# A two-layer decoder kernel on eight cores: a new order of its queues before the experts, three expert pairs split ahead instead of five, joined VectorE steps, fewer dummy matmuls

## The chip, the cores and the metric

The kernel runs on the 8 cores of one Trainium2 chip, each core on its own four of 32 sequences, with no exchange between them. The metric is the device time of the slowest core in microseconds.

## The reference, cut to what matters

Two pre-norm decoder layers on x (32 x 64 x 256), each with attention, cross-attention to a context (32 x 64 x 64) and a feed-forward part, each part added to x. The change touches layer 0 and the fillers of layer 1.

```python
x = x + _L0_attn_ref(_layernorm(x), Wq, Wk, Wv, Wp)     # 16 heads, ternary weights, activations quantized
x = x + _L0_xattn_ref(_layernorm(x), ctx, ctx)          # 32 query heads, 8 key/value heads
x = x + _L0_ffn_ref(_layernorm(x), ...)                 # 64 experts, top 8, and a shared one
x = x + _L1_attn_ref(...); x = x + _L1_xattn_ref(...); x = x + _L1_ffn_ref(...)
```

In the layer 0 attention `act_quant(t)` is `round(t * 127 / max|t|) * max|t| / 127` per row or head, with max|t| clipped at 1e-5, and `bit_linear(x, W)` uses W rounded to -s, 0 or s with s = mean|W|. Queries, keys, values, probabilities, the attention's result and its projection are all quantized so. The latent cross-attention of layer 1 multiplies four weight tensors per head; the kernel folds them into two matrices (`A_w`, `N_w`) while layer 0 runs.

## The kernel before, in words

Each core holds 2 tiles (u = 0, 1) of 128 tokens. The instructions of each engine stand in a queue written out by hand, a list of calls such as `scores(1, 0)` (tile 1, layer 0), and an engine takes its list strictly in order; semaphores connect the lists. TensorE makes products and transposes, ScalarE copies out of PSUM and exponentials, VectorE maxima, subtractions, quantization and LayerNorm statistics, GpSimd some elementwise steps.

**Layer 0 up to the experts.** For each tile: LayerNorm, quantize, transpose, q/k product and v product with ternary weights (`attention_qk`, `attention_v`; the weights come from `weight_sums` on TensorE, then `thresholds` and `ternary(m)` on VectorE, m = 0 to 3 for q, k, v and output), `quantize_qk` and `quantize_v`, `scores`, `attention_less_max`, `attention_exp`, `quantize_probs` (GpSimd), `attention_probs_T`, `attention_attend`, `probs_sums` and `probs_scales` (L1675 to L1678), `quantize_y` (L1683 to L1695), `dequantize_y` (GpSimd), `yT`, `project_out`, `quantize_out` (L1701 to L1713), LayerNorm, `cross_query` (L1562), `query_T`, `cross_scores` (L511), and so on through the cross-attention to `moe_xT`, `logits` and the routing.

**The folds.** Between these calls stand 8 pieces of the weight fold, each of four steps g, t, a, n (`fold_g_piece(m)` on TensorE, `fold_g_copy(m)` on ScalarE, and so on), with a dependency of each on the one before. Their weights are loaded in two halves by DMA; `fold_n_piece` (L379) needs woT, the last of a half.

**The context keys.** `cross_keys(u)` exists twice: on ScalarE, 8 copies for one half of the keys, and on GpSimd, one tensor_tensor of 128x1024 (L1438) for the other half, into the buffer `kq` in which the attention's probabilities were.

**The experts.** 66 experts (64, the shared one and an empty one) are 33 pairs p. SyncE loads pair p into one of 6 stages; the load waits until pair p - 6 has been split. `split_hi(p)` (ScalarE, part of L939) writes the high float16 part of the weights into a ring, `split_lo(p)` (VectorE, L1578) the low part. The first five pairs have places in the ring that the fold's weights don't use, so their splits may go before the folds are done. The first 25 pairs run jointly for both tiles in a loop: TensorE does `expert_in(p + 2)` (L662), `routing_in(p + 2)`, `expert_out(p)` (L689), ScalarE Silu, `split_hi(p + AHEAD)` and a rounding, VectorE two products and `split_lo(p + AHEAD)`. `AHEAD` is 5. The other 8 pairs run in units of one tile, between the end of layer 0 and the start of layer 1.

**Dummy matmuls.** `keep_warm(n, bank)` (L335) issues n matmuls of 128x512 on constants into a bank that nobody reads; 54 of them are issued.

The TensorE list of the stretch around 29 us, as it was:

```python
            fold_a_piece(1)
            keep_warm(3, 6)
            fold_n_piece(0)
            scores(1, 0)
            attention_probs_T(0, 0)
```

and ScalarE's around the first expert split:

```python
            fold_n_copy(2)
            split_hi(0)
            fold_g_copy(4)
            yT(1, 0)
            split_hi(1)
```

Of the kernel before, what the change touches and what calls it, by code (L numbers as in the profile page):

```python
# [20 lines left out]
P = 128  # L21
SEQ = 64
D = 256
# [19 lines left out]
AHEAD = 5  # L43
# [46 lines left out]
STATS = (("bn", 6), ("am", 1), ("sc", 1), ("dq", 1), ("c3", 3), ("e3", 3), ("cq", 3), ("mx", 48), ("t", 48),  # L90
# [4 lines left out]
class Chain:  # L95
# [10 lines left out]
    def mine(self, who):  # L106
        self.dve.wait_ge(self.sem, self.last[who])

# [28 lines left out]
def build(nc, x_in, ctx_in, consts, maskb, picks, l0w, router, experts, wproj, wout, wqrT, wkrT, wkcqT, wq,  # L137
          wkckv, woT, ffn_w, ffn_scale, down_scale, out):
    with ExitStack() as ctx:
        def sb(name, shape, dt=F32):  # L140
            return ctx.enter_context(nc.sbuf_tensor(name, shape, dt))
# [54 lines left out]
        dq3 = cst[:, C_DQ:C_DQ + 48].rearrange("p (a h) -> p a h", a=3)[:, :, 0]  # L196
# [8 lines left out]
        wabs = wsum[:, 4:8]  # L205
        wup = wsum[:, 8:12]
        wlow = wsum[:, 12:16]
        wq3 = wsum[:, 16:19]
        weps = wsum[:, 19:20]
        A_w = sb("A_w", [P, DC, 1024])  # L210
# [112 lines left out]
        def _(pe):  # L323
# [265 lines left out]
            attention_probs_T(1, 1)
            attention_attend(1, 0)  # L590
            fold_n_piece(2)
            attention_attend(1, 1)
            yT(0, 0)
            fold_t_piece(3)
            project_out(0, 0, ternp)
            fold_g_piece(4)
            keep_warm(1, 6)
            yT(1, 0)
            fold_a_piece(3)
            project_out(1, 0, ternp)  # L600
# [4 lines left out]
            fold_g_piece(5)  # L605
            fold_a_piece(4)
            query_T(0, 0)
            fold_n_piece(4)
# [3 lines left out]
            cross_scores(1, 0)  # L612
            cross_probs_T(0, 0, 0)
            cross_probs_T(0, 0, 1)
            fold_g_piece(6)
            cross_attend(0, 0, 0)
            cross_scores(0, 1)
            cross_probs_T(1, 0, 0)
            fold_a_piece(5)
            cross_probs_T(1, 0, 1)  # L620
            cross_attend(0, 0, 1)
            cross_probs_T(0, 1, 0)
            cross_scores(1, 1)
            cross_probs_T(0, 1, 1)
            cross_attend(0, 1, 0)
            cross_attend(1, 0, 0)
            cross_attend(0, 1, 1)
            cross_attend(1, 0, 1)
            cross_probs_T(1, 1, 0)
            cross_probs_T(1, 1, 1)  # L630
            fold_n_piece(5)
            cross_attend(1, 1, 0)
# [12 lines left out]
            keep_warm(1, 6)  # L645
# [1462 lines left out]
```

## Time and profile before

| what | us |
|---|---|
| median of 3 runs (lowest to highest) | 206.32 (206.12 to 206.44) |
| the profiled execution | 206.16 |
| span of its slowest core, 5 | 204.4 |
| spans of cores 0 to 7 | 203.1, 204.3, 200.7, 200.2, 201.3, 204.4, 202.9, 200.2 |
| TensorE, VectorE, ScalarE, GpSimd busy (core 5) | 191.6, 165.5, 133.5, 75.4 |

The span runs from a core's first to its last instruction; about 1.8 us of the profiled execution's time lie around it. In the rows, a line such as `29.05 1.12 PE L379 MATMUL ...` gives start and duration in us, engine, line of the kernel and shapes; what stands in brackets at its end is how long the engine was idle before and what ended the wait.

### The profile page before, as it was taken

To read this page: it belongs to the slowest core of one execution; us is meant where nothing else is said; L and a number is where in the kernel's file an instruction comes from. 1 tells how busy PE (TensorE), PEld (TensorE's weight loads), DVE (VectorE), ACT (ScalarE), POOL (GpSimd) and SP (SyncE) were. 2 spreads that over 40 slices of the span, in tenths; PEclk is the share of its full clock that TensorE was granted. 3 is DMA by queue.
4 is the path that set the end of the run, shared out by engine and by line. 5 is a ranking of instruction groups with operands and counts; after the bars stand their busy time and mean duration, and the time that the engine had idled before them with its cause. 6 is when DMAs were issued, how large, how long until landed. Compare 5 with 4: busy or idle time off the path is not lost.

```text
span 204.4 us, 5090 instructions; the slowest of 8 cores (200.2 to 204.4 us)
## 1 busy us (share of the span) xinstructions
PE 191.6 (94%) x1869; PEld 153.0 (75%) x1869; DVE 165.5 (81%) x397; ACT 133.5 (65%) x339; POOL 75.4 (37%) x112
## 2 busy tenths in 40 slices
PE   5689979999999988999999999999999999999993
PEld 2245837887577866988888888999857778888881
DVE  0979886997788797959788778987987899898954
ACT  2299966754575676888887788956763523483481
POOL 3302543732242227734444533453610201553262
PEclk9999988999999999999999999999999999999998
DMA  5999999950034056994899985000000000000001
GB/s 123 235 208 388 202 194 348 344 180 13 0 105 155 2 153 175 315 339 139 309 262 285 314 290 162 0 3 3 0 0 5 0 3 2 0 3 0 0 3 51
DMA packets 9432, 27.15 MB, mean 133 GB/s; under 512 B 1216, under 2 KB 2048, under 8 KB 8704
## 3 DMA queue, kind: packets, MB, share of 16 engines
q1 hardware_dynamic: 9120, 26.60, 44.3%
q10 hardware_dynamic: 288, 0.23, 0.5%
q8 instruction: 15, 0.25, 0.5%
q14 instruction: 9, 0.07, 0.1%
HBM read 26.56 MB, written 0.26 MB: 131 GB/s over the span
## 4 chain that ended last, share of the span: by engine, by line
PE 69%; DVE 11%; DMA 11%; SPq 3%; POOL 2%; issue 2%; ACT 1%; POOLq 0%
PE PS L662 15%; DMA wreg<-woT_dram 11%; PE PS L689 8%; PE PS L326 6%; PE PS L736 5%; PE PS L369 3%; PE PS L813 3%; PE PS L360 3%; PE PS L747 3%; PE PS L379 2%; PE PS L349 2%; PE PS L758 2%; PE PS L511 2%; PE PS L527 2%; DVE wreg L1843 2%; PE PS L454 2%
## 5 line engine op out<-in xcount | busy, mean ns | idle before, releaser
L662 PE MATMUL PS<-xT_hi,wreg 128*128 128x256 f16 x200 | 36.7, 273 | 0.5 <-issue 0.5
L1578 DVE SCALAR_TENSOR_TENSOR wreg<-stage,wreg 128x768 f16<-128x768 f32 x33 | 32.3, 981 | 0.4 <-ACT wreg L939 0.4
L1484 POOL TENSOR_TENSOR hid<-hid 128x256 f16<-128x256 f32 x25 | 21.8, 871 | 27.0 <-ACT hid L939 27.0
L939 ACT ACTIVATE wreg<-stage 128x768 f16<-128x768 f32 x33 | 27.5, 836 | 0.7 <-DMA stage<-experts_dram 0.6
L662 PE MATMUL PS<-xT_lo,wreg 128*128 128x256 f16 x100 | 27.3, 273 | 0.0
L1394 POOL TENSOR_TENSOR rstds<-rstds,nhalf 128x1 f32<-128x1 f32 x12 | 8.1, 675 | 42.0 <-DVE rstds L1558 41.8
L939 ACT ACTIVATE hid<-hid 128x128 f16<-128x128 f32 (+1 forms) x53 | 17.9, 358 | 6.4 <-DVE hid L1861 5.2
L662 PEld LDWEIGHTS PS<-xT_hi,wreg 128*128 128x128 f16 x200 | 19.6, 98 | 3.2 <-ACT A_w L939 1.0
L689 PE MATMUL PS<-wreg,hid 128*128 128x256 f16 x150 | 20.6, 273 | 0.3 <-POOL hid L1484 0.3
L335 PE MATMUL PS<-ones 128*128 128x512 bf16 x54 | 16.8, 410 | 2.4 <-POOL values L1389 2.4
L1856 DVE SCALAR_TENSOR_TENSOR hid<-PS,hid 128x256 f32<-128x256 f32 x25 | 10.5, 421 | 8.4 <-ACT hid L1197 8.2
L689 PEld LDWEIGHTS PS<-wreg,hid 128*128 128x128 f16 x150 | 14.4, 98 | 2.3 <-POOL hid L1484 0.6
L1566 DVE TENSOR_REDUCE st<-PS 128x8 f32<-128x512 f32 x16 | 11.0, 685 | 4.2 <-PE PS L454 3.0
L939 ACT ACTIVATE opT<-PS 128x256 f32<-128x256 f32 (+1 forms) x16 | 6.5, 409 | 11.4 <-PE PS L326 11.2
L736 PE MATMUL PS<-xT_hi,wreg 128*128 128x128 f16 x128 | 12.5, 219 | 0.0
L326 PEld LDWEIGHTS PS<-cst,E 128*128 128x128 f32 x68 | 7.4, 142 | 6.5 <-issue 4.5
L326 PE MATMUL PS<-cst,E 128*128 128x128 f32 x68 | 10.4, 281 | 2.1 <-ACT E L939 2.0
L736 PE MATMUL PS<-xT_lo,wreg 128*128 128x128 f16 x64 | 11.5, 219 | 0.0
L1568 DVE TENSOR_TENSOR E<-PS,st 128x512 f32<-128x512 f32 x16 | 11.1, 692 | 0.5
L1861 DVE TENSOR_TENSOR hid<-PS,hid 128x256 f32<-128x256 f32 x25 | 10.6, 424 | 0.9
L959 ACT ACTIVATE PT<-PS 128x512 f32<-128x512 f32 x12 | 6.8, 596 | 6.5 <-PE PS L326 6.5
L335 PEld LDWEIGHTS PS<-ones 128*128 128x128 bf16 x54 | 5.7, 113 | 7.0 <-POOL values L1389 2.4
(225 smaller groups left out, 489.1 us busy)
## 6 DMA issues: line engine op xcount, KB each, us to landing
stage<-experts_dram SPq DMA_DIRECT2D x33, 384.0 KB, 5.4
wreg<-ffn_w_dram SPq DMA_DIRECT2D x6, 384.0 KB, 5.8
wreg<-wq_dram SPq DMA_DIRECT2D x2, 1024.0 KB, 21.3
wreg<-woT_dram SPq DMA_DIRECT2D x2, 1024.0 KB, 25.5
wreg<-wkcqT_dram SPq DMA_DIRECT2D x2, 768.0 KB, 19.9
wreg<-l0w_dram SPq DMA_DIRECT2D x4, 256.0 KB, 8.9
kq<-picks_dram SPq DMA_DIRECT2D x2, 512.0 KB, 5.3
wreg<-wqrT_dram SPq DMA_DIRECT2D x2, 384.0 KB, 12.6
```

The costliest lines, as they stand in the source:

```text
L326: last = pe.transpose(dst[:, k * P:(k + 1) * P], src, ident)
L335: pe.matmul(PS[:, bank, 0:512], ones[:, 0:64].bitcast(BF16), rep(ones[:].bitcast(BF16), 2), start=True, stop=True)
L662: last = pe.matmul(ps_gu[s][:, TOK * h:TOK * h + TOK], w16[:, w + off:w + off + P], xT[:, c], start=(k == 0), stop=(k == 5))
L689: last = pe.matmul(acc[u], h[s][:, u * P:u * P + P], w16[:, w + off:w + off + D], start=(p == 0 and k == 0), stop=False, skip_group_check= ...
L736: last = pe.matmul(PS[:, bank, P * h:P * h + P], w16[:, w + off:w + off + P], xT[:, c, toks], start=(e == 0), stop=(e == 5))
L939: return act.activation(o, i, ACT.Copy, **kw)
L1484: pool.tensor_tensor(b_lo[p % 2], b_h[p % 2], b_hi[p % 2], ALU.subtract).then_inc(S.h_lo, 1)
L1566: o.step((u, h), dve.tensor_reduce(half(T[u].rmax, h), g16(half(psW[u], h), SEQ), AX.X, ALU.max))
L1568: dve.tensor_tensor(g16(half(E[u], h), SEQ), g16(half(psW[u], h), SEQ), b3(half(T[u].rmax, h), SEQ), ALU.subtract).then_inc(sub_done, 1)
L1578: dve.scalar_tensor_tensor(w16[:, w + WCOLS:w + 2 * WCOLS], stage[:, p % STAGES], WSCALE, w16[:, w:w + WCOLS], ALU.mult, ALU.subtract).the ...
L1856: o.step(s, dve.scalar_tensor_tensor(b_a[s], ps_gu[p % GU][:, TOK:2 * TOK], 1.0 / WSCALE, b_sg[s], ALU.mult, ALU.mult))
L1861: dve.tensor_tensor(b_h[s], ps_rw[s], b_a[s], ALU.mult).then_inc(S.h32, 1)
```

## The change

- `AHEAD = 5` becomes `SPLIT_FIRST, SPLIT_AGAIN = 3, (8, 16)`: pairs 0 to 2 are split before the loop, iteration p splits pair p + 3, and iterations 8 and 16 split one more, so that the loop ends as before with pairs 0 to 29 split.
- `thresholds` is one scalar_tensor_tensor for all three values instead of three tensor_scalars, with three constants set by memsets at the start.
- The scales of the heads are computed for both tiles at once (`head_scales()`, 3 steps instead of 8 and `query_scales`); the factor of the queries moves into ScalarE's copy in `qkT` as a scale.
- The lists of all four engines between the first LayerNorm and the experts are put in another order: the v products directly behind the q/k products; `ternary(2)` ahead of `quantize_qk` and `ternary(3)` ahead of the softmax; on ScalarE `cross_keys(0)` first and `cross_keys(1)` after `attention_copy(1, 1)`, `split_hi(0)` behind `yT(1, 0)`; on GpSimd `mask_bias` ahead of `quantize_probs` and both `cross_keys` behind `dequantize_y(1)`; on VectorE the three splits at other places; both `routing_T` behind `expert_in(1)`.
- `keep_warm` calls: 18 matmuls taken out and 8 put in before the experts, 4 taken out in layer 1, so 40 instead of 54 by the calls.

```diff
-AHEAD = 5
+SPLIT_FIRST, SPLIT_AGAIN = 3, (8, 16)
+def ahead(p):
+    return SPLIT_FIRST + p + 1 + sum(p >= q for q in SPLIT_AGAIN)
...
 TensorE
             weight_sums(0, 2, 0)
             attention_xT(0)
-            keep_warm(1, 6)
             attention_xT(1)
             keep_warm(4, 6)
             weight_sums(2, 3, 1)
+            keep_warm(1, 6)
+            attention_qk(0)
+            attention_qk(1)
+            fold_g_piece(0)
+            attention_v(0)
+            attention_v(1)
             keep_warm(2, 6)
-            attention_qk(0)
-            fold_g_piece(0)
-            attention_qk(1)
-            keep_warm(7, 6)
-            fold_t_piece(0)
-            keep_warm(1, 6)
             fold_g_piece(1)
             keep_warm(1, 6)
+            fold_t_piece(0)
             qkT(0, 0)
+            keep_warm(6, 6)
+            fold_a_piece(0)
+            keep_warm(1, 6)
+            qkT(1, 0)
             weight_sums(3, 4, 2)
+            fold_t_piece(1)
+            scores(0, 0)
             keep_warm(2, 6)
-            fold_a_piece(0)
-            attention_v(0)
-            attention_v(1)
-            fold_t_piece(1)
-            qkT(1, 0)
-            scores(0, 0)
             fold_a_piece(1)
-            keep_warm(3, 6)
             fold_n_piece(0)
             scores(1, 0)
+            fold_g_piece(2)
             attention_probs_T(0, 0)
...
             moe_xT(0, 0)
-            keep_warm(1, 6)
             fold_g_piece(7)
-            keep_warm(1, 6)
             fold_a_piece(6)
-            keep_warm(1, 6)
+            fold_n_piece(6)
+            moe_xT(1, 0)
             logits(0)
-            keep_warm(1, 6)
-            moe_xT(1, 0)
             fold_t_piece(7)
-            keep_warm(1, 6)
             logits(1)
-            fold_n_piece(6)
+            fold_n_piece(7)
             fold_a_piece(7)
-            fold_n_piece(7)
...
             expert_in(0)
+            expert_in(1)
             routing_T(0)
-            expert_in(1)
             routing_T(1)
...
             causal_xT(1)
-            keep_warm(2, 4)
+            keep_warm(1, 4)
             causal_qk(1)
...
             causal_attend(1, 0)
+            causal_attend(1, 1)
             keep_warm(1, 4)
-            causal_attend(1, 1)
-            keep_warm(2, 4)
             query_T(0, 1)
-            keep_warm(1, 4)
             yT(1, 1)
...
 ScalarE
             attention_copy(1, 0)
             attention_copy(1, 1)
+            fold_g_copy(3)
+            cross_keys(1)
+            yT(0, 0)
+            fold_n_copy(2)
             fold_a_copy(2)
+            yT(1, 0)
             fold_t_copy(3)
+            fold_g_copy(4)
             split_hi(0)
             fold_a_copy(3)
...
-                split_hi(p + AHEAD)
+                for q in range(ahead(p - 1), ahead(p)):
+                    split_hi(q)
...
 GpSimd
             keys(1, 0)
+            mask_bias()
             quantize_probs(0, 0)
             quantize_probs(0, 1)
-            cross_keys(0)
-            mask_bias()
             quantize_probs(1, 0)
             quantize_probs(1, 1)
             dequantize_y(0)
+            dequantize_y(1)
+            cross_keys(0)
             cross_keys(1)
-            dequantize_y(1)
             rsqrt(0, S.x_var, 1, S.x_rstd)
...
 VectorE
+            for k, scale in enumerate((0.5, -0.5, 1.0)):
+                o.step("thirds", dve.memset(thirds[:, k:k + 1], scale / (D * D)))
...
-                dve.tensor_scalar(wup[:, lo:hi], ps, 0.5 / (D * D), 0.5 * EPS, ALU.mult, ALU.max)
-                dve.tensor_scalar(wlow[:, lo:hi], ps, -0.5 / (D * D), -0.5 * EPS, ALU.mult, ALU.min)
-                o.step("w", dve.tensor_scalar(wabs[:, lo:hi], ps, 1.0 / (D * D), EPS, ALU.mult, ALU.max))
+                o.mine("thirds")
+                o.step("w", dve.scalar_tensor_tensor(wsum3[:, lo:hi], b3(ps, 3), EPS * D * D, rep(thirds[:], hi - lo), ALU.max, ALU.mult))
...
-            query_scales()
-            head_scales(1)
-            head_scales(0)
+            head_scales()
+            ternary(2)
             quantize_qk(0)
             quantize_qk(1)
-            ternary(2)
+            quantize_v(0)
+            quantize_v(1)
             thresholds(3, 4, 3)
             out_scale()
-            quantize_v(0)
-            quantize_v(1)
+            ternary(3)
             attention_less_max(0, 0)
             attention_less_max(0, 1)
             probs_sums(0, 0)
             attention_less_max(1, 0)
             attention_less_max(1, 1)
             probs_sums(0, 1)
+            probs_scales(0)
+            probs_sums(1, 1)
+            quantize_y(0)
             probs_sums(1, 0)
-            probs_scales(0)
-            quantize_y(0)
-            ternary(3)
-            probs_sums(1, 1)
             probs_scales(1)
             quantize_y(1)
             quantize_out(0)
```

## Rows read from the trace of the kernel before

**Rows 1.** The cores: span and mean granted clock, cores 1 and 5.
```profile
core 1: 204.3 us, clock 1.000
...
core 5: 204.4 us, clock 0.989
```

**Rows 2.** Timeline, ScalarE near 42 us (start, us, instruction): core 1, 5, 7.
```profile
44.07 0.84 ACT L939 ACTIVATE wreg<-stage 128x768 f16<-128x768 f32 x1 [2.44 <-DMA stage<-experts_dram]
45.09 0.37 ACT L939 ACTIVATE opT<-PS 128x256 f32<-128x256 f32 x1
...
43.76 0.84 ACT L939 ACTIVATE wreg<-stage 128x768 f16<-128x768 f32 x1 [0.62 <-DMA stage<-experts_dram]
...
39.95 0.84 ACT L939 ACTIVATE wreg<-stage 128x768 f16<-128x768 f32 x1 [0.99 <-DMA stage<-experts_dram]
```

**Rows 3.** Timeline, TensorE, first expert matmul: core 1, core 7.
```profile
75.86 0.27 PE L662 MATMUL PS<-xT_hi,wreg 128*128 128x256 f16 x1 [0.53 <-issue]
...
71.74 0.27 PE L662 MATMUL PS<-xT_hi,wreg 128*128 128x256 f16 x1 [0.53 <-issue]
```

**Rows 4.** Timeline, TensorE, `fold_n_piece(0)`: core 5, core 1.
```profile
29.05 1.12 PE L379 MATMUL PS<-wreg 128*64 128x256 f32 x4 [1.49 <-DMA wreg<-woT_dram]
...
29.11 0.65 PE L379 MATMUL PS<-wreg 128*64 128x256 f32 x4 [1.22 <-DMA wreg<-woT_dram]
```

**Rows 5.** Windows: from:to, length, PE, PEld, DVE, ACT, POOL busy, PEclk, DMA.
```profile
30.20:32.10 1.90, 1.90 (x17) 0.81 (x18) 0.00 (x0) 1.18 (x3) 0.62 (x1) 0.50 0.94 262
...
29.10:30.70 1.60, 1.59 (x20) 0.75 (x20) 1.21 (x2) 0.89 (x3) 0.62 (x1) 1.00 1.14 197
...
82.00:128.00 46.00, 46.00 (x426) 41.27 (x424) 38.16 (x68) 38.97 (x93) 21.03 (x25) 1.00 0.83 266
```

**Rows 6.** Timeline, VectorE: six rows of core 1, one of core 5.
```profile
35.08 0.40 DVE L1683 TENSOR_REDUCE st<-PS 128x16 f32<-128x256 f32 x1
...
41.99 0.29 DVE L1695 TENSOR_SCALAR E<-E 128x256 f32<-128x256 f32 x1
42.20 0.41 DVE L1701 TENSOR_REDUCE st<-PS 128x1 f32<-128x256 f32 x1
...
43.69 0.35 DVE L1711 TENSOR_SCALAR E<-E,st 128x256 f32<-128x256 f32 x1
...
46.74 0.43 DVE L1701 TENSOR_REDUCE st<-PS 128x1 f32<-128x256 f32 x1 [1.37 <-PE PS L496]
...
48.97 0.41 DVE L1562 TENSOR_SCALAR xn<-x,moment,rstds 128x256 f32<-128x256 f32 x1
...
36.58 0.40 DVE L1683 TENSOR_REDUCE st<-PS 128x16 f32<-128x256 f32 x1
```

**Rows 7.** Timeline, core 1: GpSimd's second `cross_keys`, VectorE's L1675 and L1690.
```profile
38.49 1.91 POOL L1438 TENSOR_TENSOR kq<-xT_lo,cst 128x1024 f32<-128x1024 f32 x1 [0.40 <-PE PS L326]
...
34.66 0.22 DVE L1675 TENSOR_SCALAR st<-st 128x16 f32<-128x16 f32 x1
...
36.06 0.49 DVE L1690 TENSOR_TENSOR st<-st 128x16 f32<-128x16 f32 x1
...
39.34 1.09 DVE L1675 TENSOR_SCALAR st<-st 128x16 f32<-128x16 f32 x1
...
41.41 0.11 DVE L1690 TENSOR_TENSOR st<-st 128x16 f32<-128x16 f32 x1
```

**Rows 8.** Timeline, ScalarE, core 5: eight copies of `cross_keys(1)`.
```profile
22.81 2.43 ACT L939 ACTIVATE fw<-xT_lo,cst 128x128 f32<-128x128 f32 x8
```

**Rows 9.** Timeline, TensorE: `cross_scores(0, 0)` on core 1; layer 1 on core 5.
```profile
51.26 1.09 PE L511 MATMUL PS<-fw,opT 64*64 64x512 f32 x8
...
163.19 0.61 PE L335 MATMUL PS<-ones 128*128 128x512 bf16 x2
164.01 0.44 PE L326 MATMUL PS<-cst,xn 128*128 128x128 f32 x2 [0.22 <-DVE xn L1562]
```

**Rows 10.** The page, part 5: the splits of VectorE (count, busy, mean ns).
```profile
L1578 DVE SCALAR_TENSOR_TENSOR wreg<-stage,wreg 128x768 f16<-128x768 f32 x33 | 32.3, 981 | 0.4 <-ACT wreg L939 0.4
```

More of the change, by code:

```diff
@@ L204, in build @@
         wmag = wsum[:, 0:4]
[L205 to L208, printed above, removed]
+        wsum3 = wsum[:, 4:16].rearrange("p (m k) -> p m k", k=3)
+        wup, wlow, wabs = [wsum3[:, :, k] for k in range(3)]
         weps = wsum[:, 19:20]
+        thirds = sb("thirds", [P, 3])
+        head_st = sb("head_st", [P, TILES * 7])
+        am2 = head_st[:, 0:TILES]
+        c3, e3 = [head_st[:, lo:lo + TILES * 3].rearrange("p (u a) -> p u a", a=3) for lo in (TILES, TILES * 4)]
         A_w = sb("A_w", [P, DC, 1024])
@@ L605, in _ @@
             fold_g_piece(5)
+            query_T(0, 0)
             fold_a_piece(4)
-            query_T(0, 0)
-            fold_n_piece(4)
             cross_scores(0, 0)
@@ L612, in _ @@
             cross_scores(1, 0)
+            fold_n_piece(4)
             cross_probs_T(0, 0, 0)
+            fold_a_piece(5)
             cross_probs_T(0, 0, 1)
+            cross_probs_T(1, 0, 0)
+            cross_probs_T(1, 0, 1)
+            cross_scores(0, 1)
             fold_g_piece(6)
+            cross_scores(1, 1)
             cross_attend(0, 0, 0)
[L617 to L620, printed above, removed]
+            cross_probs_T(0, 1, 0)
+            cross_probs_T(0, 1, 1)
             cross_attend(0, 0, 1)
-            cross_probs_T(0, 1, 0)
-            cross_scores(1, 1)
-            cross_probs_T(0, 1, 1)
+            cross_probs_T(1, 1, 0)
             cross_attend(0, 1, 0)
+            cross_attend(0, 1, 1)
             cross_attend(1, 0, 0)
-            cross_attend(0, 1, 1)
             cross_attend(1, 0, 1)
-            cross_probs_T(1, 1, 0)
             cross_probs_T(1, 1, 1)
+            cross_attend(1, 1, 0)
             fold_n_piece(5)
-            cross_attend(1, 1, 0)
             cross_attend(1, 1, 1)
@@ L1053, in qkT @@
                 n = TILES * layer + u + 1
-                opT_copy(u, S.a_qkT_ps, n, S.a_qkT, 4)
+                act.wait_ge(S.a_qkT_ps, n)
+                copy(opT[u].rearrange("p c q -> p (c q)"), psW[u][:, 0:4 * P], scale=HD ** -0.25).then_inc(S.a_qkT, 1)
                 act.wait_ge(S.a_qkT, n)
@@ L1157, in _ @@
             query_T(1, 0)
+            split_hi(1)
+            fold_t_copy(5)
             cross_copy(0, 0)
+            cross_copy(1, 0)
             fold_n_copy(4)
@@ L1161, in _ @@
             cross_exp(0, 0, 1)
-            fold_t_copy(5)
-            fold_g_copy(6)
-            cross_copy(1, 0)
             cross_exp(1, 0, 0)
+            cross_exp(1, 0, 1)
             cross_copy(0, 1)
-            cross_exp(1, 0, 1)
-            split_hi(3)
+            split_hi(2)
             cross_exp(0, 1, 0)
@@ L1171, in _ @@
             cross_copy(1, 1)
+            fold_g_copy(6)
             cross_exp(1, 1, 0)
             cross_exp(1, 1, 1)
+            fold_a_copy(5)
             fold_n_copy(5)
-            fold_a_copy(5)
-            split_hi(4)
             fold_t_copy(6)
@@ L1461, in _ @@
             keys(1, 0)
+            mask_bias()
             quantize_probs(0, 0)
             quantize_probs(0, 1)
-            cross_keys(0)
-            mask_bias()
             quantize_probs(1, 0)
@@ L1468, in _ @@
             dequantize_y(0)
+            dequantize_y(1)
+            cross_keys(0)
             cross_keys(1)
-            dequantize_y(1)
             rsqrt(0, S.x_var, 1, S.x_rstd)
@@ L1605, in quantize_x @@
                 o.mine(u)
-                o.step(u, dve.tensor_reduce(T[u].am, xn[u], AX.X, ALU.max, apply_absolute_value=True))
+                o.step(u, dve.tensor_reduce(am2[:, u:u + 1], xn[u], AX.X, ALU.max, apply_absolute_value=True))
                 o.mine(u)
-                o.step(u, dve.tensor_scalar(T[u].am, T[u].am, EPS, 1.0 / 127.0, ALU.max, ALU.mult))
+                o.step(u, dve.tensor_scalar(am2[:, u:u + 1], am2[:, u:u + 1], EPS, 1.0 / 127.0, ALU.max, ALU.mult))
                 o.mine(u)
-                o.step(u, dve.reciprocal(T[u].sc, T[u].am))
+                o.step(u, dve.reciprocal(T[u].sc, am2[:, u:u + 1]))
                 o.mine(u)
@@ L1861, in _ @@
                 dve.tensor_tensor(b_h[s], ps_rw[s], b_a[s], ALU.mult).then_inc(S.h32, 1)
-                split_lo(p + AHEAD)
+                for q in range(ahead(p - 1), ahead(p)):
+                    split_lo(q)
             def unit_h(k):
```

108 lines of the change are left out of this document (45 added, 63 removed).

## The prediction

> **What bounds the kernel now.** I read the cores first. The two slowest, 1 and 5, have equal spans although core 5 shows a lower mean clock [rows 1]; what the clock took on core 5 must have been given back. The stage timeline of ScalarE says where: the first expert split, `split_hi(0)`, waits for the DMA of expert pair 0 on seven of the eight cores (three are shown), and the copy of `yT(1, 0)` stands behind it in ScalarE's queue [rows 2]. From the start of that split to the first expert matmul it is 75.86 - 44.07 = 31.8 us on core 1 and 71.74 - 39.95 = 31.8 us on core 7 [rows 2, 3]. So layer 0 ends where the landing of pair 0 puts it (slow cores near 44, fast ones near 40), and what follows the first expert matmul takes about 128.5 us on all of them.
>
> An earlier transfer holds the slow cores too. `fold_n_piece(0)` waits on TensorE for the first half of woT, which lands near 29.1 on cores 0, 1, 5 and 6 (two are shown), and `scores(1, 0)` is queued behind it. Core 5 stood 1.49 us there, core 1 only 1.22 us [rows 4]. After it core 5 had a granted clock of 0.50 (the 1.2 GHz level) until 32.1, core 1 had 1.00 (2.4 GHz) [rows 5]. That put core 5's first `quantize_y` at 36.58 instead of 35.08, 1.5 us late [rows 6]; core 1 then lost the same time at pair 0, where `project_out(1, 0)` came late and VectorE stood 1.37 us ahead of `quantize_out(1)` [rows 6]. The expert stage is TensorE's: 46.00 busy of 46 us, VectorE 38.16, ScalarE 38.97 [rows 5].
>
> **The change, part by part, on core 1's times.**
>
> Ahead of 29.1 us. Fewer small VectorE steps (thresholds in one, head scales of both tiles together), v products straight after qk, ternary(2) and ternary(3) earlier. All of this ends at `fold_n_piece(0)`, still waiting for woT at 29.1: worth 0 on the slow cores. No cover is lost either: TensorE arrives there near 27.1 by my walk through the queues. But three dummy matmuls went from just ahead of it (one dummy is 0.2 to 0.3 us, from two in 0.61 [rows 9]; the trace counts 54 in all, the diff leaves 40), so it will stand about 2 us.
>
> From 29.1 to `quantize_y(1)`. VectorE's row of steps up to the first `quantize_y` has the same number of reductions and subtractions, and its two `probs_scales` now meet GpSimd's `quantize_probs`, which came forward: I put the start at 36.1 against 35.08. After that it is shorter: ternary(3) (about 1.4 us) is gone from between, and so is the 0.9 us that L1675 lost to GpSimd. L1695 of tile 1 ended at 41.99 + 0.29 = 42.3 [rows 6]; I get 40.2. Gain 2.1 us.
>
> GpSimd. Both `cross_keys` now stand behind `dequantize_y(1)`. The trace shows what one does to VectorE: L1438 runs 38.49 to 40.40, and L1675, begun at 39.34, ends at 40.43 with 1.09 us instead of 0.22; L1690, with two inputs in SBUF, took 0.49 beside GpSimd work and 0.11 without [rows 7]. In the new order GpSimd is at it from 40.9 to 44.6 (0.65 + 1.91 + 1.85 behind 40.2). `quantize_out(0)` starts near 41.4, since ScalarE now makes `cross_keys(1)`, 2.43 us of eight copies [rows 8], ahead of the copy of `yT(0, 0)`. Its L1711 comes 1.49 us after its start (43.69 - 42.20 on core 1), at 42.9, just behind the start of the second `cross_keys`; L1711 and L1713 then go at 44.6. Neither was seen beside GpSimd work: lower bound 0, upper the whole 1.7 us; I take the upper one, as L1675 is the nearest row. The Trainium skill (SBUF — State Buffer, "Who interferes with whom") says that a float32 tensor_scalar within SBUF can lock the port pair it shares with GpSimd, and that a two-input step contends with GpSimd reads; the two rows of L1675 and L1690 agree. By it the hold is the same 1.7 us for L1713 even if L1711 slips in between, and without it the forecast would be 1.0 us lower. From L1711 to the second `quantize_out` it is 1.6 us: 46.2 instead of 46.74. So 2.1 us have become 0.5.
>
> ScalarE. `split_hi(0)` now follows the copies of `yT(1, 0)`, t3 and g4, which are done by 43.8; the landing at 44.0 delays only fold copies that have 1 us to spare. The anchor of the old kernel is gone. Splits 3 and 4 go to the expert loop: two more among 25, at 0.98 us of VectorE each [rows 10], against 8 us spare there [rows 5]; pair p + 2 is split before `expert_out(p - 1)` is through, and the ring keeps its six stages of lead. Cost 0; were the cover gone, under 2 us.
>
> TensorE to the experts. `cross_scores(0, 0)` began at 51.26 [rows 9]; `cross_query(0)` was ready at 49.4 (48.97 + 0.41) [rows 6] and TensorE, not it, was late. Now fold n4 is moved behind, and TensorE waits for `cross_query(0)`, ready at 48.8: then query_T 0.3 and a4 0.85, cross_scores at 50.0. Gain 1.25. From there TensorE was never idle, 24.6 us to the first expert matmul. Five dummies leave (-1.1), n4 enters (+0.6), `moe_xT(1, 0)` now waits about 0.35 for its LayerNorm: 24.5, against 24.6. Both `routing_T` behind `expert_in(1)` push the first Silu by one copy, +0.15. Sum without a clock drop: -1.25 - 0.1 + 0.15 = -1.2.
>
> The clock. A wait of 1.49 us dropped it, one of 1.22 did not [rows 4, 5]. Now all four slow cores stand about 2 us, and 0.5 us more shortly before. I expect a drop on at least one. Its price is bounded by 0 (it comes too late) and 1.5 us [rows 6]; 0.7 to 1.5 taken. Nothing absorbs it any more, as pair 0's landing no longer sets the end; it eats the 1.2.
>
> Layer 1. Four dummies go. In its first gap TensorE waits anyway for a ScalarE copy; around 163 us `query_T(0, 1)` starts at 164.01 when xn lands [rows 9], dummies or not. Worth 0.
>
> **Sum.** Profiled execution 206.16 us: span 204.4 and 1.8 around it; the median of the runs is 0.16 above. -1.2 + 0.7 to 1.5 gives -0.5 to +0.3; middle -0.1, so 206.2 by the median.
>
> **Rivals.**
> 1. No costly drop (core 1 took 1.22 us unharmed; against: the wait grows by half). 206.3 - 1.2 = 205.1. Chance 0.20.
> 2. VectorE isn't held at L1711 and L1713 (GpSimd slower to start, or these steps go beside it; for: L1670 is not held in the same stretch). Then 1.0 less: 205.3 with the drop, 204.2 without. Chance 0.15.
> 3. Slower: layer 1 drops the clock too. Without its dummies TensorE stands some 0.1 + 0.7 + 0.35 us between 162.3 and 164.9, against 0.5 before. It decides if that is enough on one of the late cores; then `latent_queries` and `project_out(1, 1)` run at 1.2 GHz, price as at 29 us, +1.5: 207.7 with the likeliest case. Chance 0.15.
> 4. The change does nothing: pair 0's landing still sets the end, because the fold copies behind `split_hi(0)` are late after all: 206.3, inside the likeliest case.
>
> **Numbers.** Likeliest case (drop, VectorE held) 0.45, own range 205.8 to 206.7; rivals 1 to 3 as given; 0.05 unforeseen, slower. This kernel's measurement tells 0.2% (0.4 us) from no change. Faster: rivals 1 and 2 nearly whole, and a quarter of the likeliest, 0.44. Slower: rival 3, the rest, and a quarter of the likeliest, 0.30. Same 0.26. The range reaches down past rival 1 to 204.6 and up to 207.4.
>
> **What would show it.** The first expert matmul near 76 on a core with 0.5 clock after 29, near 74.7 without; `scores(1, 0)` at 29.7 on slow cores; L1711 or L1713 of tile 0 near 1.5 us or longer, ending with L1438; `split_hi(0)` with hardly a wait and nothing of the end depending on it; the fast cores (3, 7) later than before, near 73, so that spans draw together; the expert loop at its old pace. I am wrong if TensorE reaches `fold_n_piece(0)` late enough to keep its clock, if VectorE runs free beside GpSimd, or if the reordered queues make stalls between 50 and 66 us that my walk has not.

## The result, and the profile after

The changed kernel takes 219.08 us, median of 4 runs (218.26 to 219.26); the kernel before 206.38 beside it. The ratio is 1.061, 95% interval 1.054 to 1.067. A fifth run of it, not in that median, took 221.55, and one of the four of the kernel before 213.80. The forecast was 206.2, range 204.6 to 207.4. What is called a low core below is one whose mean granted clock over a run is under 0.98; ratios with an interval compare the faster runs of each kernel, and six runs of 229 to 240 us (the kernel before and four experiments), in which several cores of one die stood under 0.90 at once, are left out of the ranges and counts, though not of the medians.

The cores, span and mean granted clock, answer to [rows 1]:

```profile
core 0: 202.3 us, clock 1.000
core 1: 202.8 us, clock 0.983
core 2: 201.3 us, clock 0.995
...
core 6: 216.1 us, clock 0.909
core 7: 217.3 us, clock 0.914
```

Six cores end between 201.3 and 202.9, ahead of the 204.4 of the kernel before. Two end 13 to 14 us later, and their clock says why. In the other runs one to three cores end that late, and other ones: 12 of 40 cores in 5 runs were low. In the kernel before, measured beside the experiments, 42 of 784 cores were (32 of 98 runs). Twelve of those 98 runs took 215.7 to 222.8 us, with one or two cores at a mean clock of 0.91 to 0.94: a long stay at the low level is in the kernel before too, and the change makes a rare thing the rule.

TensorE's timeline around `fold_n_piece(0)` (now L384), cores 7 and 1, answers to [rows 4]:

```profile
26.43 0.65 PE L384 MATMUL PS<-wreg 128*64 128x256 f32 x4
27.01 1.11 PE L459 MATMUL PS<-kq,opT 64*64 64x256 f32 x16
29.44 0.86 PE L354 MATMUL PS<-wreg 64*96 64x64 f32 x8 [1.33 <-ACT N_w L935]
...
34.85 1.97 PE L365 MATMUL PS<-hid,wreg 96*128 96x64 f32 x8
...
24.90 0.65 PE L384 MATMUL PS<-wreg 128*64 128x256 f32 x4
25.48 1.11 PE L459 MATMUL PS<-kq,opT 64*64 64x256 f32 x16
27.93 0.86 PE L354 MATMUL PS<-wreg 64*96 64x64 f32 x8 [1.34 <-ACT N_w L935]
```

`fold_n_piece(0)` waits for no DMA on any core of this run. The wait stands two steps behind it: `fold_g_piece(2)` (L354) waits 1.33 us for `fold_n_copy(0)` (N_w). On the other cores it is 0.8 to 1.3. Behind it the same eight products of L365 take 1.97 us on core 7; on core 0, at full clock, they take 1.10. VectorE and ScalarE of core 1 show who made the copy late:

```profile
23.54 1.19 DVE L1596 TENSOR_SCALAR proj<-wreg,wsum 128x512 f32<-128x512 f32 x1
24.77 0.75 DVE L1598 SCALAR_TENSOR_TENSOR proj<-wreg,wsum,proj 128x512 f32<-128x512 f32 x1
25.44 0.68 DVE L1562 TENSOR_REDUCE st<-PS 128x8 f32<-128x512 f32 x1
26.16 0.69 DVE L1564 TENSOR_TENSOR E<-PS,st 128x512 f32<-128x512 f32 x1
...
26.88 0.63 ACT L951 ACTIVATE E<-E 128x512 f32<-128x512 f32 x1 [1.84 <-DVE E L1564]
27.42 0.36 ACT L935 ACTIVATE N_w<-PS 128x256 f32<-128x256 f32 x1
```

The first two are `ternary(3)`, moved ahead of the softmax. It puts the first `attention_less_max` at 25.44, so ScalarE stands 1.84 us ahead of `attention_exp(0, 0)`, with `fold_n_copy(0)` queued behind it.

The clock of core 1, then of core 7, in windows (from:to, length, PE, PEld, DVE, ACT, POOL busy, PEclk, DMA, GB/s), answers to [rows 5]:

```profile
28.00:29.00 1.00, 1.00 (x11) 0.93 (x12) 1.00 (x3) 0.80 (x2) 0.30 (x2) 1.00 0.96 213
29.00:30.00 1.00, 1.00 (x6) 0.61 (x5) 0.97 (x2) 0.74 (x3) 0.53 (x1) 0.50 1.15 246
33.00:34.00 1.00, 1.00 (x11) 1.00 (x10) 0.93 (x4) 0.00 (x0) 0.25 (x1) 1.00 1.07 436
...
31.00:32.00 1.00, 0.90 (x4) 0.71 (x4) 1.00 (x2) 0.52 (x1) 0.05 (x1) 0.50 0.97 401
60.00:64.00 4.00, 4.00 (x19) 2.27 (x19) 0.80 (x2) 0.64 (x3) 0.00 (x0) 0.50 0.00 0
68.00:70.00 2.00, 2.00 (x18) 1.78 (x17) 1.97 (x4) 1.47 (x3) 1.04 (x1) 0.90 0.00 0
```

Core 1 falls to 0.50 at 29 us and is back at 33. Core 7 falls at 31 us and comes back at 68: 37 us at the 1.2 GHz level, with TensorE busy all the time from 32 us on. Both have the same queue, and both stood 1.3 us; why the one was back after 4 us and the other was not, no run shows. The first expert matmul, core 2 (no such drop) and core 7, answers to [rows 3]:

```profile
72.55 0.28 PE L660 MATMUL PS<-xT_hi,wreg 128*128 128x256 f16 x1 [0.48 <-ACT A_w L935]
...
88.66 0.28 PE L660 MATMUL PS<-xT_hi,wreg 128*128 128x256 f16 x1 [0.47 <-ACT A_w L935]
```

From `fold_n_piece(0)` to there it is 46.4 us on core 2 (from 26.16), 47.8 on core 1 and 62.2 on core 7. So a drop that comes back costs 1.4 us, one that stays costs 15.8. What follows takes 128.6 to 128.8 us on both (201.3 - 72.55, 217.3 - 88.66), as before.

### The profile page after: what moved, and what is told of

The parts are those of the page before. It is cut to its first block, busy times and chain, and to the rows that moved or that the text cites. A ratio compares the mean times of both kernels' runs of the same rounds, so it can differ in the third digit from the quotient of the medians.

```text
span 217.3 us, 5055 instructions; the slowest of 8 cores (201.3 to 217.3 us)
## 1 busy us (share of the span) xinstructions
PE 204.7 (94%) x1855; PEld 164.3 (76%) x1855; DVE 163.3 (75%) x388; ACT 133.1 (61%) x339; POOL 75.6 (35%) x112
## 4 chain that ended last, share of the span: by engine, by line
PE 70%; DVE 16%; issue 4%; DMA 4%; POOL 3%; ACT 1%; SPq 0%; POOLq 0%; DVEq 0%; ACTq 0%
PE PS L660 15%; PE PS L687 7%; PE PS L331 6%; PE PS L734 5%; PE PS L365 4%; DMA wreg<-l0w_dram 4%; PE PS L374 4%; PE PS L354 3%; PE PS L516 3%; PE PS L384 3%; PE PS L811 3%; PE PS L745 2%; PE PS L481 2%; PE PS L756 2%; PE PS L532 2%
## 5 line engine op out<-in xcount | busy, mean ns | idle before, releaser
L1480 POOL TENSOR_TENSOR hid<-hid 128x256 f16<-128x256 f32 x25 | 22.8, 910 | 26.6 <-ACT hid L935 26.6
L1574 DVE SCALAR_TENSOR_TENSOR wreg<-stage,wreg 128x768 f16<-128x768 f32 x33 | 31.6, 964 | 0.4 <-ACT wreg L935 0.4
L1390 POOL TENSOR_TENSOR rstds<-rstds,nhalf 128x1 f32<-128x1 f32 x12 | 8.7, 727 | 43.9 <-DVE rstds L1554 43.9
L340 PE MATMUL PS<-ones 128*128 128x512 bf16 x40 | 13.7, 458 | 2.4 <-POOL values L1385 2.4
L374 PEld LDWEIGHTS PS<-hid,wreg 128*128 128x128 f32 x64 | 10.5, 245 | 1.8 <-issue 1.4
L365 PEld LDWEIGHTS PS<-hid,wreg 96*128 96x128 f32 x64 | 11.5, 262 | 0.4
L365 PE MATMUL PS<-hid,wreg 96*128 96x64 f32 x64 | 11.6, 344 | 0.0
L354 PEld LDWEIGHTS PS<-wreg 64*96 64x96 f32 x64 | 7.8, 202 | 4.8 <-issue 4.8
```

What stands on the lines that cost most here:

```text
L340: pe.matmul(PS[:, bank, 0:512], ones[:, 0:64].bitcast(BF16), rep(ones[:].bitcast(BF16), 2), start=True, stop=True)
L354: last = pe.matmul(ps_g[:, k:k + 64], staged["wqrT"][:, 2 * m + j, 96 * c:96 * c + 96], staged["wkrT"][:, 2 * m + j], start=True, stop=True)
L365: last = pe.matmul(ps_ft[:, 64 * j:64 * j + 64], staged["wkcqT"][:, 2 * m + j, P * c:P * c + P], fold_g[:, (2 * j + c) * 64:(2 * j + c) * ...
L374: last = pe.matmul(ps_a[:, P * c + 64 * j:P * c + 64 * j + 64], staged["wq"][:, 2 * m + j, P * c:P * c + P], fold_t[:, 64 * j:64 * j + 64] ...
L1480: pool.tensor_tensor(b_lo[p % 2], b_h[p % 2], b_hi[p % 2], ALU.subtract).then_inc(S.h_lo, 1)
L1574: dve.scalar_tensor_tensor(w16[:, w + WCOLS:w + 2 * WCOLS], stage[:, p % STAGES], WSCALE, w16[:, w:w + WCOLS], ALU.mult, ALU.subtract).the ...
```

## The experiments

Medians in us, the range of the runs in brackets; "beside" is the kernel before on the same chip, run in turns with it.

| kernel | time | beside | runs with a low core |
|---|---|---|---|
| e1_fill | 211.44 (207.14 to 212.81) | 207.12 | 3 of 4 |
| e2_before_less3 | 207.36 (205.14 to 221.10) | 207.12 | 3 of 9 |
| e3_copy_first | 219.61 (219.19 to 220.04) | 207.12 | 4 of 4 |
| e4_burst_later | 212.31 (211.10 to 213.35) | 207.12 | 4 of 4 |
| e5_fill_all | 210.34 (205.91 to 210.71) | 206.23 | 4 of 6 |
| e6_ternary_back | 209.31 (208.46 to 213.58) | 206.23 | 4 of 4 |
| e7_before_ternary_first | 218.65 (216.78 to 221.35) | 206.23 | 4 of 4 (27 of 32 cores) |
| e8_small_steps | 209.96 (206.16 to 214.47) | 206.23 | 2 of 4 |
| e9_guarded | 210.96 (209.52 to 211.86) | 205.95 | 6 of 6 |
| e10_before_eight | 205.38 (203.54 to 213.02) | 205.95 | 1 of 12 |
| e11_split_anchor | 212.94 (205.69 to 215.24) | 205.95 | 3 of 4 |
| e12_before_minus14 | 211.56 (206.25 to 215.42) | 205.95 | 3 of 4 |
| e13_guarded_five | 206.62 (205.09 to 207.61) | 206.87 | 0 of 10 |
| e14_before_small_eight | 205.82 (204.38 to 210.83) | 206.87 | 2 of 11 |
| e15_ternary_first_filled | 206.85 (205.27 to 207.70) | 206.87 | 0 of 10 |
| e16_guarded_more | 206.65 (205.84 to 207.82) | 206.87 | 0 of 12 |
| e17_waits_five | 206.28 (205.61 to 213.37) | 206.41 | 1 of 12 |
| e18_before_eight_two | 206.53 (204.42 to 212.25) | 206.41 | 1 of 11 |

**e7, e15: one line makes it.** In the kernel before, VectorE:

```diff
             quantize_v(1)
+            ternary(3)
             attention_less_max(0, 0)
...
             quantize_y(0)
-            ternary(3)
```

> The kernel before with the same line moved the other way: ternary(3) ahead of the softmax, nothing else changed, all dummies in place. Theory E: TensorE then waits 1 to 2 us ahead of the first attention_probs_T near 28 us, one or more cores drop there and stay at 0.50 for 30 us and more: 214 to 220. Rival C (the new order behind the wait is needed to keep the clock low): a drop comes back after 3 us, 206.5 to 208.

TensorE of core 0:

```profile
30.67 0.66 PE L326 MATMUL PS<-cst,kq 128*128 128x128 f32 x4 [2.04 <-POOL kq L1408]
31.25 0.89 PE L349 MATMUL PS<-wreg 64*96 64x64 f32 x8
...
33.40 1.97 PE L360 MATMUL PS<-hid,wreg 96*128 96x64 f32 x8
```

With every dummy matmul in place, this line alone takes the old kernel from 206.2 to 218.7. In the profile six of eight cores fell between 30 and 34 us; one came back at 45, the others between 55 and 58. Cores 2 and 4 had the same 2.04 us and kept 1.00. Then the same with the wait filled, `keep_warm(9, 6)` between `scores(1, 0)` and `attention_probs_T(0, 0)`:

> The kernel before with ternary(3) moved ahead of the softmax, and nine dummies in the wait of 2.04 us that this makes ahead of the first attention_probs_T. Theory E: the wait, not the later softmax, is what dropped five to seven cores to 0.50 for 20 us in the kernel without the nine (217 to 221). Filled, most cores keep their clock: 206 to 210, spans of undisturbed cores 201 to 204 plus at most 0.3. Rival: the stretch behind it is too thin by itself; four or more cores again at 213 to 216.

```profile
28.36 2.12 PE L335 MATMUL PS<-ones 128*128 128x512 bf16 x9
30.47 0.65 PE L326 MATMUL PS<-cst,kq 128*128 128x128 f32 x4
```

These are rows of core 3. The softmax is as late as in e7, the wait is gone, and no core of 80 was low; core 0 even stood 1.44 us for woT and kept 1.00. So the late softmax and the small products behind it don't lose the clock by themselves here. The nine dummies end the idle time and add dense work at once, and e4 below shows that dense work acts by itself; which of the two saved the clock, e15 doesn't tell.

**e6: the line taken out of the change.** `ternary(3)` behind `quantize_y(0)` again, all else as changed.

> The changed kernel with one line moved: ternary(3), 1.9 us of VectorE, goes back from ahead of the softmax to behind quantize_y(0). The first attention_less_max, and with it the first exponential and the fold_n_copy(0) behind it, come 1.9 us earlier. Theory E: the wait of 1.3 us ahead of fold_g_piece(2) is made by this move alone; it goes (under 0.3 us left), no core stays at 0.50 past 35 us, and the time is 205 to 208, short drops at the other waits remaining. Rival: TensorE reaches fold_n_piece(0) as before and the copy is late for another reason (the wait stays over 0.8 us), 216 to 219.

The wait at `fold_g_piece(2)` and the drops at 30 us went. Seven cores fell between 45 and 49 us instead, at a wait of 1.54 us ahead of `query_T(0, 0)` that had been 0.5 to 0.6, and came back between 51 and 57 (core 0 shown). Core 6 stood 1.15 us three steps earlier and 0.16 here, and kept 1.00.

```profile
46.31 0.69 PE L331 MATMUL PS<-cst,xn 128*128 128x128 f32 x2 [1.54 <-DVE xn L1558]
46.80 1.81 PE L374 MATMUL PS<-hid,wreg 128*128 128x64 f32 x8
```

`ternary(3)`, 1.9 us of VectorE, now stands between the two `quantize_y`, and what follows comes that much later for TensorE. The line makes a wait at either place. The time was 209.3, above what I gave.

**e1, e3, e5: the waits of the changed kernel.** e1 puts `keep_warm(5, 6)` ahead of `fold_g_piece(2)`; e3 puts `fold_n_copy(0)` ahead of `attention_exp(0, 0)` on ScalarE; e5 has e1's five, two more ahead of `fold_a_piece(1)`, three ahead of `query_T(0, 0)`, one between the two `attention_xT` and layer 1's four.

> The changed kernel with five dummy matmuls put into TensorE's wait of 1.3 us ahead of fold_g_piece(2). Theory A: this wait, behind scores(1, 0), is what drops the clock, and a core that drops there can stay at 0.50 until about 68 us; with TensorE kept at work no core shows 0.50 between 30 and 68 us, all spans lie at 201 to 203.5, and the time is 204 to 205.5, ratio to the kernel before 0.990 to 0.996. Rival B: the whole stretch up to 40 us is too thin of work in the new order, wherever the dummies stand, or the drop comes from outside the core; then one to three cores are again at 216 to 217.5 and the time stays at 218 to 219.

> The changed kernel with fold_n_copy(0) ahead of attention_exp(0, 0) in ScalarE's list, so that fold_g_piece(2) finds its input. The wait is then split: none ahead of fold_g_piece(2), about 0.9 us ahead of the first attention_probs_T, whose probabilities come no earlier. Theory A: the length of the single wait counts; 0.9 instead of 1.3 us keeps the clock on all cores, 204 to 205.5. If what counts is how much TensorE works in the whole stretch from 26 to 30 us, nothing is won, since the idle time is moved and not filled: one to three cores at 216 to 217.5, time 216 to 219.

> The changed kernel with dummy matmuls in all the waits that the two traces show near a drop: 5 ahead of fold_g_piece(2), 4 instead of 2 ahead of fold_a_piece(1), 3 ahead of query_T(0, 0), 1 between the two attention_xT, and layer 1's four put back. Theory A2: a drop needs no single long wait; several of 0.5 to 0.8 us close together do it (with the one place filled, cores dropped at 14, 26 and 48 us). With all filled no core shows 0.50 for longer than 2 us, spans 201 to 203.5, time 204 to 205.5, and it is the fastest so far. Rival B: the new order keeps TensorE on small float32 work and drops come whatever is filled: still one or two cores at 207 to 210 in each run, time 208 to 212.

e1: no core over 210.6 any more, but in its profile cores fell at 12 to 13 us (three, behind waits of 1.4 to 1.7 near 11 us, on cores whose first weights came late), at 27 us (one, behind 0.54 and 0.83) and at 48 to 49 us (two, at 0.60). e3: the wait was only moved, and one to three cores stayed low as before (core 1, low from 32 to 70 us):

```profile
30.28 0.66 PE L331 MATMUL PS<-cst,kq 128*128 128x128 f32 x4 [0.86 <-POOL kq L1404]
31.60 0.66 PE L331 MATMUL PS<-cst,kq 128*128 128x128 f32 x4 [0.66 <-POOL kq L1404]
```

So it is not one wait's length: 0.86 and 0.66 with 0.66 of work between them were enough on this core. Cores 0, 3, 6 and 7 had the same pair and kept 1.00. e5: none of eight cores fell in the profile, but four of six runs had a core at 208.3 to 208.9 with a mean clock near 0.967. Rival B was right about the time; where it came from was still hidden.

**e9, e13, e16: a drop without a wait.** e9 is e6 with five dummies ahead of `fold_n_piece(0)`, six ahead of `query_T(0, 0)`, two more ahead of `fold_a_piece(1)`, one between the two `attention_xT`, and layer 1's four.

> The changed kernel with ternary(3) back behind quantize_y(0) and dummy matmuls in the waits that are left: 4 instead of 2 ahead of fold_a_piece(1), 5 ahead of fold_n_piece(0) (a late woT), 6 ahead of query_T(0, 0) (where the kernel with ternary(3) alone put back stood 1.54 us and dropped on six cores), 1 between the two attention_xT, layer 1's four put back. Theory A2 and E together: no core drops for more than 3 us, spans 200.5 to 203, time 203 to 205, the most even of all kernels here. Rival: in every other run one core still shows 0.967 or less and 208 us; then something that no wait in the profile shows drops it, time 206 to 210.

Every run had exactly one core at 207.4 to 210.1. The profile caught it, core 2:

```profile
68.00:69.00 1.00, 1.00 (x12) 0.93 (x10) 0.82 (x4) 0.85 (x3) 0.30 (x1) 1.00 0.18 57
69.00:70.00 1.00, 1.00 (x7) 0.88 (x8) 0.58 (x2) 0.06 (x1) 0.26 (x1) 0.53 0.03 8
```

From 60 to 69 us TensorE is busy to the last hundredth, and at 69 the clock falls, to come back at 83, 4 us into the expert matmuls. The other seven cores did the same work at 1.00. This is where the change had taken five single dummies out between `moe_xT(0, 0)` and `logits(1)`. e13 puts them back, e16 adds four more around 38 to 52 us.

> The guarded kernel with the five single dummy matmuls between moe_xT(0, 0) and logits(1) put back where the change took them out. Theory F: in that stretch TensorE has no gap, but its work is small float32 products that do not hold the clock; one core in nearly every run of the guarded kernel fell there at 69 us and came back at 83, 7 us (0.967 and 207.4 to 210.1). With the five in place no core shows 0.967: spans 201 to 204, time 204 to 206, against 209.5 to 211.9. Rival: the drop at 69 us has nothing to do with them; still one core at 208 to 210 in most runs.

> The guarded kernel with the five put back and four more dummies: two ahead of project_out(0, 0) (a wait of 0.45 us), one behind yT(1, 0), one ahead of cross_scores(1, 0), where cores of two other kernels fell at 42 to 46 us. Theory F: single dummies in a gapless stretch hold the clock, they cost 0.2 us each where TensorE is the bound, and take away the drops that are left: no core under 0.98 in any run, time 204.5 to 206 with the smallest spread. If the kernel with the five alone shows no drops either, this one is 0.4 to 0.6 us slower than it.

No low core in 10 and in 12 runs. The five cost about a microsecond (the first expert matmul from 72.7 to 74.0 in e9, 73.8 to 75.4 in e13), and take away the 7 us of the low core: 206.62 instead of 210.96. Without drops both are still a little behind the faster runs of the kernel before: ratio 1.007 (1.003 to 1.011) for e13 and 1.012 (1.008 to 1.016) for e16, whose median is that of e13. That the five hold the clock is shown (one core low in each of 6 runs against none in 22); that small products lose it is argued from where the drop lay, as seven cores did them without one.

**e4: what brings the clock back.** `keep_warm(10, 6)` ahead of `project_out(0, 0)`, nothing done about the wait.

> The changed kernel with ten dummy matmuls of 128x512 put ahead of project_out(0, 0), near 39 us on a core at full clock and near 44 us on one at 0.50; the wait at 27 us stays. Theory D: a core stays at 0.50 because what TensorE does from 31 to 67 us (small float32 products and transposes) does not bring the clock back although it is busy without a gap, while dense bfloat16 columns do. Then the dropped cores return to 1.00 during or just behind the ten dummies and end near 208 to 211 instead of 216 to 217.5; the others lose 10 x 0.22 less the 0.44 they wait there, 1.7 us, to 203 to 204.5; time 209 to 213. Rival: how long a core stays at 0.50 is fixed by something else (a time, another core), then the dropped cores end at 219 to 221 and the time is 220 to 223.

Core 3, low since 31 us: the ten dummies, and the windows around them.

```profile
44.14 4.47 PE L340 MATMUL PS<-ones 128*128 128x512 bf16 x10
48.40 1.18 PE L501 MATMUL PS<-proj,opT 128*128 128x256 f32 x4
```

```profile
47.00:48.00 1.00, 1.00 (x4) 0.32 (x3) 0.00 (x0) 0.00 (x0) 0.40 (x1) 0.50 0.00 0
48.00:49.00 1.00, 1.00 (x5) 0.86 (x4) 0.00 (x0) 0.00 (x0) 0.00 (x0) 0.65 0.00 0
49.00:50.00 1.00, 1.00 (x9) 0.95 (x8) 0.39 (x1) 0.00 (x0) 0.00 (x0) 1.00 0.00 0
```

The clock returned at 48 us, on core 7, the other low one, too; in the profile of the changed kernel it took until 68. The core ended at 210.2, not 217, and in four runs none ended behind 211.3. A short drop needs no such help: core 6 of this profile fell at 28 us and was back at 33, ahead of its ten.

**e2, e12: the dummies alone, old order.** e2 takes out the three ahead of `fold_n_piece(0)`, e12 all fourteen that the change took net: one between the two `attention_xT`, those three, one ahead of `yT(1, 0)`, the five and layer 1's four.

> The kernel before with only the three dummy matmuls ahead of fold_n_piece(0) taken out; nothing else is changed. TensorE's wait there grows by 0.7 us on every core, to 1.3 to 2.2 us on the cores with a late woT. Theory A (a wait of more than about 1.3 us near 28 us drops the clock, and the order behind it does not matter): one or more cores stay at 0.50 for 30 us and more, time 214 to 220. Rival C: only the new order behind the wait keeps a core at 0.50; in the old order the clock comes back after 3 us as on core 5 of the kernel before, and the time is 206.3 to 207.5.

> The kernel before in its own order with 14 dummy matmuls taken out at the places where the change took them: one between the two attention_xT, three ahead of fold_n_piece(0), one ahead of yT(1, 0), five between moe_xT and logits, four in layer 1. Theory E: the dummies were not the cover of the 1.3 us wait, the order was; drops come now and then in layer 1 (1.5 us each) and at woT, none stays low in most runs: 205 to 208, with a long run here and there as in the kernel before. Rival, the change's dummies as the cause: one to three cores at 214 to 217 in every run, 216 to 220.

e2: ratio 1.005 (0.999 to 1.012), within what the measurement can't tell from nothing, though in one run a low core ended at 219.3. In its profile core 4 stood 2.60 us for woT, fell at 28 and was back at 33. e12 is worse than expected: drops began at 28, 35, 43, 45 and 160 us, three runs of four over 210. In the old order too the dummies seem to cover something; four runs are few beside 6 of 17 with a low core in the kernel before.

**e10, e14, e18: the old order with more of them.** Eight instead of three ahead of `fold_n_piece(0)`; e14 with the small VectorE steps and three splits ahead besides; e18 with two more ahead of `project_out(0, 0)`. e8 has the small steps and the splits alone, with the old lists.

> The kernel before with eight instead of three dummy matmuls ahead of fold_n_piece(0). On cores with a late woT they fill 1.1 of the 1.2 to 1.5 us of waiting, on the others they cost up to 1.1 us that pair 0's landing mostly hides. Theory A: the occasional long runs of the kernel before (212 to 218 us, one core at 0.93 to 0.96) come from this wait and go; every run lies at 204 to 207. Rival: they come from elsewhere and stay as frequent as beside it, about one run in five.

> The kernel before with its lists, its dummies and its order, and only the parts of the change that are not order: the thresholds in one step, the head scales of both tiles together with the factor in ScalarE's copy, and three pairs split ahead instead of five. By my sum these are worth 0 to -0.3 us where pair 0's landing or woT's sets the pace, and the splits moved into the expert loop cost 0: ratio 0.998 to 1.000, and the expert stage from the first expert matmul to its end as long as before within 0.2 us. Rival: the splits cost in the loop, 0.98 us each, ratio 1.005 to 1.010. No more long drops than the kernel before has.

> The kernel before in its order, with eight dummies ahead of fold_n_piece(0), and the parts of the change that are not order: thresholds in one step, head scales of both tiles together, three pairs split ahead. By my sum the small steps end at waits for DMA and are worth 0 to 0.3 us, the moved splits cost 0: time as the kernel with eight dummies alone (205.4 there, 0.997 of the kernel before), 204.8 to 205.6. Rival: the two splits added to the expert loop cost up to 2 us, 206 to 207.5.

> The kernel before with eight dummies ahead of fold_n_piece(0) and two more ahead of project_out(0, 0). Theory F: the one long run in twelve that was left with the eight goes; the two cost at most 0.4 us, hidden on cores where pair 0 lands late: every run at 204 to 206.5, middle 205.0 to 205.5, against 206 to 207 for the kernel before with its long runs. Rival: the two are paid in full and the long runs stay as rare as they were: 205.5 to 206, one run in twelve over 209.

e10: ratio 0.997 (0.993 to 1.001), one run in twelve with a low core against 6 of 17 beside it, too few to call it fewer. e14: 1.000 (0.995 to 1.006). e18: 1.003 (0.998 to 1.008). From the first expert matmul to the end it is 128.55 us in e8 and 128.5 in e10, so the moved splits cost 0.1 us or less. e8's own ratio, 1.010 (1.001 to 1.020), is slower than I expected, but its four runs, two with low cores, are too few to price the small steps. e18's two dummies bought nothing: a core fell at 44 us all the same.

**e11: the old anchor.** e9 with `split_hi(0)` ahead of `yT(1, 0)`.

> The guarded kernel with split_hi(0) ahead of yT(1, 0) on ScalarE, as in the kernel before. My prediction's theory: on cores where pair 0 lands late (43 to 44 us) the copy of yT(1, 0) waits for it again, and the first expert matmul comes 31 to 32 us behind the start of that split, up to 75.5, against 72.5 to 73.5 on all cores without this line: spans 202 to 204.5, 1 to 1.5 us more for the slowest core. Rival: the anchor was worth nothing, because pair 0 has landed by the time ScalarE comes to it (all cores within 0.3 us of the guarded kernel).

```profile
43.22 0.84 ACT L940 ACTIVATE wreg<-stage 128x768 f16<-128x768 f32 x1 [3.28 <-DMA stage<-experts_dram]
...
44.48 1.16 PE L501 MATMUL PS<-proj,opT 128*128 128x256 f32 x4 [1.86 <-ACT opT L940]
```

Two cores had a late pair 0 (core 3 shown). TensorE stood 1.86 and 2.00 us for the copy of `yT(1, 0)` and fell there; first expert matmul at 80.6 and 81.8. On the six others it came between 72.8 and 74.0, as in e9. The anchor was real, but its price can't be read apart from the drop.

**e17: the changed order, guarded.** e5 with the five back.

> The changed kernel in its own order, ternary(3) ahead of the softmax, with dummies in its waits (as in the kernel with all waits filled, which still had one core at 208.5 in five runs of six) and the five between moe_xT and logits back. Theory F: the 208.5 came from 69 us; with the five no core under 0.98 in any run, time 205 to 207, about as the guarded kernel with the five. Then what the new order is worth without drops is that time against 205.4, the middle of the runs of the kernel before that have no low core: nothing or a small loss. Rival: drops at 30 us go on in this order, one run in two at 208 or more.

One run of twelve with a low core, ratio 1.004 (1.000 to 1.009). Runs without a low core have their middle at 206.15, those of the kernel before beside it at 206.02. It holds 20 dummies more than the changed kernel. With the dummies that it needs to keep the clock, the new order is worth nothing.

## Why the prediction was wrong

- **The price of the drop.** "I expect a drop on at least one. Its price is bounded by 0 (it comes too late) and 1.5 us [rows 6]; 0.7 to 1.5 taken." This is the term of the sum that failed. A drop like that of core 5 before did cost 1.4 (core 1 after), but two cores didn't come back and lost 15.8. My upper bound came from the one drop that the trace had. Its condition was as thin: core 6 before stood 1.30 us for woT, at 27.93 and not near 29.1 as I had it, and kept its clock. I had read how the clock fell and not asked what had brought it back; nothing in the rows said that the work behind the wait would. e4 shows that ten dense dummies do, and e9 that a core can lose it in such work without a wait. What decides between 4 us and 37 stays open.
- **The place of the wait.** I had TensorE standing 2 us at `fold_n_piece(0)` for woT. In the profiled run nobody waited there (core 1 began it at 24.90, not at 29.1). woT's landing moves from run to run: the profiles of e1, e3, e4, e5 and e17, in the same order, have one to three cores that wait 0.6 to 1.4 us for it. The wait that came, 0.8 to 1.3 us at `fold_g_piece(2)`, is made by `ternary(3)`. I had costed its move at 0 because "all of this ends at `fold_n_piece(0)`", and not followed the copy queued behind the later exponential. e7 shows that the line makes such a wait in the old order, e6 that without it the wait goes in the new.
- **The anchor.** `split_hi(0)` started between 41.9 and 42.7 on the six faster cores with no wait for pair 0, and their spans drew together (201.3 to 202.9 against 200.2 to 204.4). Right. Core 2:

```profile
41.92 0.83 ACT L935 ACTIVATE wreg<-stage 128x768 f16<-128x768 f32 x1
```

- **VectorE beside GpSimd's `cross_keys`.** Forecast: one step of `quantize_out(0)` held, 1.5 us or longer. Core 2:

```profile
41.26 1.69 DVE L1702 TENSOR_SCALAR E<-E,st 128x256 f32<-128x256 f32 x1
...
40.90 1.90 POOL L1434 TENSOR_TENSOR kq<-xT_lo,cst 128x1024 f32<-128x1024 f32 x1
```

  L1702 (L1711 before) takes 0.35 on the second tile, and here it ends at 42.95, just behind `cross_keys` at 42.80: held 1.3 us, where the sum had 1.7. On cores 6 and 7, where it starts 0.3 us behind the end of `cross_keys`, it takes 0.35. Right in kind; this answers to [rows 7].
- **`cross_scores(0, 0)` to the experts.** Forecast 24.5 us; 72.73 - 48.29 = 24.4 on core 1.
- **Layer 1.** "Worth 0" was wrong on two cores. `query_T(0, 1)`, which had 0.22 us of waiting before, waits 0.59 us on the six faster cores (161.1 on core 1). Cores 1 and 3 stood at the 1.2 GHz level from 162 to 166, the other four kept 1.00; from the first expert matmul to the end they take 130.0 us instead of 128.7. This is rival 3, at 1.3 us; it doesn't set the time, as those cores end ahead of 6 and 7.
- **The splits.** Cost 0 forecast, 0.1 measured (e8).
- **The sum without a drop** was 205.1. The six cores that kept or regained it end at 202.9 at most, 204.7 with the 1.8 around the span. That is close in part by luck: core 1 reached the first expert matmul at 72.73, where the sum has about 74.7, since it didn't wait for woT, and then lost 1.3 us in layer 1, where the sum has 0. Over many runs the guarded order lies at 206 to 207 (e13, e16, e17), where the five alone put the first expert matmul at 73.8 to 75.4, against 72.5 to 73.3 on the six faster cores after. What the order gains, the dummies that it needs take back.

## What to carry to other kernels

A dummy matmul is not only there to fill a wait: in a stretch of small float32 products it can keep the clock even where TensorE shows no gap, so it isn't free to drop because "TensorE is busy there". When a step is moved on one engine, follow what is queued behind its consumer on the next engine up to TensorE's next wait, and price a possible clock drop by how long the thin work behind it lasts, not by the one drop that recovered. Look at the mean clock of each core over several runs: a rare drop shows in one profile as nothing.

## What the runs showed of the hardware

- The granted clock fell to the 1.2 GHz level after single waits of 1.2 to 2.6 us, after 0.60 (e1, cores 1 and 2), after two of 0.86 and 0.66 with 0.66 of work between (e3, core 1), and, on core 2 of e9, after 9 us of busy TensorE without a wait. On other cores the same waits did nothing (cores 2, 3 and 4 after stood 1.1 to 1.3 us at 1.00, cores 2 and 4 of e7 2.04). What picks the core, no run shows.
- Once low, with TensorE on small float32 products and transposes, it stayed so for 3 to 4 us (core 5 before, core 1 after), 7 (core 4 of e3), 14 (core 3 of e7) or 37 (cores 6 and 7 after). Ten 128x512 bfloat16 matmuls brought it back within 4.5 us on both cores of e4 that were low when they came.
- The Trainium skill (TensorE: Matmul & The Clock Gate, "A second HAM failure mode: psum-queue depth-cycling") tells of a kernel in which frequent micro-idles between groups of matmuls made the clock oscillate. The two short waits of e3 agree with it in that the clock fell behind them, though it fell once and stayed low; the drop of e9, with 1.00 busy in the microsecond of its fall, comes without any idle time at all.
